# Starting two of eight down-projection blocks inside the quantization loop, and loading down weights from GpSimd

**Profile.** The page is one execution under the profiler, slowest core; times in us unless marked ns, Lnnn a source line. Parts: engine busy times, 40 slices in busy tenths (PEclk is TensorE's granted clock), DMA queues, the critical chain, the costliest instruction groups (busy, mean ns, idle before and its releaser), DMA issues.

```text
span 4492.8 us, 29787 instructions; the slowest of 8 cores (4476.6 to 4492.8 us)
## 1 busy us (share of the span) xinstructions
PE 2808.4 (63%) x8156; PEld 796.2 (18%) x8156; DVE 1676.8 (37%) x2470; ACT 1074.7 (24%) x1183; POOL 222.3 (5%) x405
## 2 busy tenths in 40 slices
PE   7369014888888888888888871108347436725824
PEld 1124001111111111111111110003113212302311
DVE  0442653333332323333232324674613532541550
ACT  0100024333232323322223321122401311330340
POOL 0000000111110101110011100000000000000000
PEclk9679555666666666666666665559679768868957
DMA  5332841111110111111111113213123213313402
GB/s 207 123 70 35 307 139 27 43 42 43 42 43 21 48 38 42 43 43 36 28 43 43 43 55 122 74 65 117 45 75 117 71 56 104 102 37 97 129 14 87
DMA packets 209158, 327.37 MB, mean 73 GB/s; under 512 B 135985, under 2 KB 136242, under 8 KB 194658
## 3 DMA queue, kind: packets, MB, share of 16 engines
q1 hardware_dynamic: 172882, 268.82, 18.9%
q0 software_dynamic: 36112, 56.65, 5.1%
HBM read 289.68 MB, written 42.01 MB: 74 GB/s over the span
## 4 chain that ended last, share of the span: by engine, by line
PE 53%; DVE 24%; DMA 12%; ACT 6%; issue 4%; DVEq 1%; SPq 1%; ACTq 0%; POOL 0%; POOLq 0%
PE sps L725 11%; PE sps L718 11%; PE dps L1305 6%; PE avps L762 5%; PE dops L766 4%; PE avps L758 4%; DMA td<-ternd 4%; PE bcps L784 2%; DVE drow L776 2%; DVE drow L779 2%; DVE gq L1254 2%; DVE vq L1266 2%; DMA tu<-ternu 2%; PE gps L1158 2%; DVE gpb L1172 1%
## 5 line engine op out<-in xcount | busy, mean ns | idle before, releaser
L734 ACT ACTIVATE PT<-sps 128x1024 bf16<-128x1024 f32 x512 | 524.8, 1025 | 466.0 <-PE sps L725 465.9
L1305 PE MATMUL dps<-gq,td 128*128 128x512 bf16 x1024 | 288.4, 451 | 533.1 <-DVE gq L1254 286.9
L718 PE MATMUL sps<-c,onesb 1*128 1x512 bf16 x1024 | 523.4, 612 | 9.4 <-DMA c<-C8h 8.7
L725 PE MATMUL sps<-Qc,Kc 64*128 64x512 bf16 x1024 | 527.8, 617 | 0.0
L779 DVE RECIPROCAL drow<-dops 1x512 f32<-1x512 f32 x32 | 107.1, 3345 | 630.0 <-PE dops L766 630.0
L1158 PE MATMUL gps<-hA,tg 128*128 128x512 bf16 x1024 | 247.9, 386 | 87.6 <-DMA tu<-ternu 50.7
L776 DVE RECIPROCAL drow<-avps 1x512 f32<-1x512 f32 x32 | 107.3, 3352 | 414.8 <-PE avps L758 414.8
L784 PE MATMUL bcps<-drow,onecf 1*128 1x512 f32 x128 | 108.0, 936 | 238.6 <-DVE drow L776 119.5
L762 PE MATMUL avps<-PT,Vc 128*64 128x512 bf16 x512 | 243.0, 475 | 21.1 <-ACT PT L734 21.1
L788 ACT ACTIVATE bcsb<-bcps 128x512 bf16<-128x512 f32 x64 | 38.2, 597 | 909.2 <-PE bcps L784 909.2
L1162 PE MATMUL ups<-hA,tu 128*128 128x512 bf16 x1024 | 243.6, 381 | 0.0
(11 more groups left out here) (166 smaller groups left out, 2645.7 us busy)
## 6 DMA issues: line engine op xcount, KB each, us to landing
tg<-terng SPq DMA_DIRECT2D x128, 256.0 KB, 2.9
tu<-ternu SPq DMA_DIRECT2D x128, 256.0 KB, 3.2
td<-ternd SPq DMA_DIRECT2D x32, 1024.0 KB, 6.1
wmb<-wmod SPq DMA_DIRECT2D x8, 2048.0 KB, 8.7
xs<-xT SPq DMA_DIRECT2D x16, 1024.0 KB, 5.3
mb<-wgT SPq DMA_DIRECT2D x8, 2048.0 KB, 9.4
mb<-wuT SPq DMA_DIRECT2D x8, 2048.0 KB, 8.7
mb<-wdT SPq DMA_DIRECT2D x8, 2048.0 KB, 9.0
```

What stands on the lines that cost most here:

```text
L718: p.inc(TE.matmul(sps[sp][:, n2 * 512:(n2 + 1) * 512], onesb[0:1, :], cb[0:1, cs:cs + 512], start=True, stop=False), eT)
L725: p.inc(TE.matmul(sps[sp][:, n2 * 512:(n2 + 1) * 512], lhsT, Qc[bp:bp + 64, q0:q0 + 512], start=False, stop=True, tile_position=(bp, 0)), eT)
L734: p.inc(S.activation(PT[hb][:, kt * 1024:(kt + 1) * 1024], sps[sp], AF.Exp, scale=0.125), eS)
L1305: p.inc(TE.matmul(dps[buf], tdc[buf][:, oc * 128:(oc + 1) * 128], gqb[:, oc * 512:(oc + 1) * 512], start=(oc == 0), stop=(oc == 31)), eT)
```

**Starting point.**

| | before |
|---|---|
| median of 2 runs | 4501.6 us (4498.51 to 4504.7) |
| profiled execution, its own time | 4494.36 us |
| profiled execution, span of its slowest core | 4492.8 us |
| spans of the eight cores | 4476.6 to 4492.8 us |
| mean granted TensorE clock | 0.685 to 0.687 |
| TensorE matmul busy | 2808.4 us (63%) |
| VectorE busy | 1676.8 us (37%) |
| ScalarE busy | 1074.7 us (24%) |
| GpSimd busy | 222.3 us (5%) |

**Computes.**

```python
def _act_quant(x):
    scale = 127.0 / jnp.clip(jnp.max(jnp.abs(x), axis=-1, keepdims=True), 1e-05)
    xq = jnp.clip(jnp.round(x * scale), -128.0, 127.0) / scale
    return x + jax.lax.stop_gradient(xq - x)
def _bitlinear(x, w):
    return jnp.einsum('bsi,oi->bso', _act_quant(x), _weight_quant(w))
gate = jax.nn.silu(_bitlinear(x, w_gate))        # 1024 -> 4096
up = _bitlinear(x, w_up)                         # 1024 -> 4096
return _bitlinear(gate * up, w_down)             # 4096 -> 1024
...
x = x + gb * _L0_ffn_ref(h, L0_ffn_w_gate, L0_ffn_w_up, L0_ffn_w_down)
```

**Change tried.** For each group of tokens, the weight loads of blocks 0 and 1 are issued before the quantization loop. Inside the loop, once chunk oc-1 of `gqb` has been emitted, so are its two matmuls into the two `dps` banks. Blocks 2 to 7 keep their loop of 32 matmuls. All eight weight loads are issued by GpSimd (`G`, its software queue) in place of SyncE (`Y`); residual loads and stores stay on SyncE. The arithmetic and the order of accumulation within a block are unchanged.

```diff
--- before.py
+++ after.py
@@ -1246,6 +1246,17 @@
             p.inc(V.tensor_copy(gmbt, bc2), eV)
             bc2_read = p.cnt[eV]
             tok_scales = p.cnt[eV]
+            dtoks = {}
+            for d_ in (0, 1):
+                kkd = tg * 8 + d_
+                if kkd >= 2:
+                    p.wait(G, "G", eT, devac.get((kkd - 2, "mm"), 0))
+                for s_ in tern_streams:
+                    if s_[2] == "d":
+                        p.wait(G, "G", s_, tok_terns[s_])
+                dtoks[d_] = p.dma(G, "G", "dd%d" % d_, tdc[d_],
+                                  ternd[:, d_ * 4096:(d_ + 1) * 4096])
+
             def emit_qstt(oc_):
                 b2_ = oc_ % 2
                 qk_ = tg * 32 + oc_
@@ -1255,6 +1266,21 @@
                                              bq2b[b2_], g1m[:, 0:1], aq2b[b2_],
                                              ALU.mult, ALU.add), eV)
                 qs_tok[qk_] = p.cnt[eV]
+
+            def emit_dmm(oc_):
+                for d_ in (0, 1):
+                    kkd = tg * 8 + d_
+                    if oc_ == 0:
+                        p.wait(TE, "T", "dd%d" % d_, dtoks[d_])
+                        if kkd >= 2:
+                            p.wait(TE, "T", eV, devac.get((kkd - 2, "ev"), 0))
+                    p.wait(TE, "T", eV, qs_tok[tg * 32 + oc_])
+                    p.inc(TE.matmul(dps[d_], tdc[d_][:, oc_ * 128:(oc_ + 1) * 128],
+                                    gqb[:, oc_ * 512:(oc_ + 1) * 512],
+                                    start=(oc_ == 0), stop=(oc_ == 31)), eT)
+                if oc_ == 31:
+                    for d_ in (0, 1):
+                        devac[(tg * 8 + d_, "mm")] = p.cnt[eT]
             for oc in range(32):
                 b2 = oc % 2
                 qk = tg * 32 + oc
@@ -1279,34 +1305,34 @@
                 qb_tok[qk] = p.cnt[eS]
                 if oc >= 1:
                     emit_qstt(oc - 1)
+                    emit_dmm(oc - 1)
             emit_qstt(31)
+            emit_dmm(31)
             tok_gqtg = p.cnt[eV]
             for d in range(NDC):
                 buf = d % 2
                 kk = tg * 8 + d
-                dds = "dd%d" % buf
                 dxr = "dxr%d" % buf
-                if kk >= 2:
-                    p.wait(Y, "Y", eT, devac.get((kk - 2, "mm"), 0))
-                for s_ in tern_streams:
-                    if s_[2] == "d":
-                        p.wait(Y, "Y", s_, tok_terns[s_])
-                tok_wdd = p.dma(Y, "Y", dds, tdc[buf],
-                                ternd[:, d * 4096:(d + 1) * 4096])
+                if d >= 2:
+                    dds = "dd%d" % buf
+                    p.wait(G, "G", eT, devac.get((kk - 2, "mm"), 0))
+                    tok_wdd = p.dma(G, "G", dds, tdc[buf],
+                                    ternd[:, d * 4096:(d + 1) * 4096])
                 if kk >= 2:
                     p.wait(Y, "Y", eV, devac.get((kk - 2, "ev"), 0))
                 tok_x2d = p.dma(Y, "Y", dxr, x2g[buf],
                                 x2tmp[d * 128:(d + 1) * 128, ts0:ts0 + 512])
-                p.wait(TE, "T", dds, tok_wdd)
-                p.wait(TE, "T", eV, tok_gqtg)
-                if kk >= 2:
+                if d >= 2:
+                    p.wait(TE, "T", dds, tok_wdd)
+                    p.wait(TE, "T", eV, tok_gqtg)
                     p.wait(TE, "T", eV, devac.get((kk - 2, "ev"), 0))
-                for oc in range(32):
-                    p.inc(TE.matmul(dps[buf], tdc[buf][:, oc * 128:(oc + 1) * 128],
-                                    gqb[:, oc * 512:(oc + 1) * 512],
-                                    start=(oc == 0), stop=(oc == 31)), eT)
-                tok_dmm = p.cnt[eT]
-                devac[(kk, "mm")] = tok_dmm
+                    for oc in range(32):
+                        p.inc(TE.matmul(dps[buf],
+                                        tdc[buf][:, oc * 128:(oc + 1) * 128],
+                                        gqb[:, oc * 512:(oc + 1) * 512],
+                                        start=(oc == 0), stop=(oc == 31)), eT)
+                    devac[(kk, "mm")] = p.cnt[eT]
+                tok_dmm = devac[(kk, "mm")]
                 p.wait(V, "V", eT, tok_dmm)
                 p.wait(V, "V", dxr, tok_x2d)
                 p.wait(V, "V", eV)
```

**Effect.** Run time went down by 6.7%.

The changed kernel took 4194.5 us (median of 11 runs, 4188.7 to 4235.3) against 4501.0 us (median of 10 runs, 4489.9 to 4548.7) before: ratio 0.9331, 95% interval 0.9302 to 0.9359, so 6.7% faster, some 306 us. The profiled execution took 4214.2 us with a span of 4212.6 us on its slowest core, core 3; the profile before is of core 2.

A forecast was written before the change was run, and what follows sets the result against it. Bounds per group: VectorE in quantization, then TensorE and weight loads in turn. Down stage 1 + 10 + 6 x 8.8 + 2 = 66 us in place of 131, 260 us less for four groups: 4240 us, range 4190 to 4295.

The forecast's parts named there:

- the wait that it named: Down projection before the change: TensorE waits 28 times for a weight load, 8.8 us each, 246.2 us in all.
- The change puts 64 of the 256 matmuls, 17.6 us, into the quantization loop: Quantization loop: two matmuls fit per 2.2 us chunk with room, leaving about 1 us of them behind the last chunk.
- forecast: about 10: Down stage, block 2: its load starts only when blocks 0 and 1 end together, so about 10 us stay exposed.
- The wait ahead of block 1: Down stage: the change removes this wait for a weight load.
- those from block 4 on: Down stage: loads estimated at 7 to 9 us run under the previous block's 8.8 us, hidden or sticking out by 1 us.
- 6 x 8.8 us: Down stage, blocks 2 to 7: six blocks at 8.8 us each within the group's sum of 66 us.
- a lower granted clock once TensorE has fewer pauses: Down stage, clock 0.78 before: named as something that can take some gain back; no size given.
- The end of the stage: End of each group (scaling, store, first gate load): stays as it was; the group's sum ends with 2 us.
- The way to no gain: GpSimd's queue: six late loads per group at 20 us and more put the stage at 130 us, kernel about 4500 us.
- The 17.4 us of the one 2 MB load: GpSimd's queue: time needed for 2 MB, given as reason that block 2's load stays exposed, about 10 us.

**Why the prediction was right, and where it was off.**

**Direction and size.** Forecast were 4240 us, a range of 4190 to 4295, and 66 us per down stage in place of 131. Measured were 4194.5 us and 56.4 us in place of 133.6. The time lies inside the range, but only 4.5 us above its fast end, less than the noise: the interval of the ratio, 0.9302 to 0.9359, is 4187 to 4212 us. The direction was right, and so was the wait that it named, for weight loads that stand behind the scaling and the store on SyncE; the size was 45 us too cautious, so that the range held by a narrow margin.

**The main cause of the gain is the order of the issues, not the interleaving.** The prediction counted both and did not rank them. Before, SyncE ran in program order: store of block d, which waits for VectorE, then the weight load of block d+1. The trace before shows it for block 1 (start us, length us, engine, line, operation, idle time before it and its releaser):

```profile
3277.51 0.69 DVE L1316 TENSOR_TENSOR ob<-dps,gmbt 128x512 f32<-128x512 f32 x1 [8.75 <-PE dps L1305]
3278.30 0.75 DVE L1319 SCALAR_TENSOR_TENSOR ob<-ob,gbv,x2g 128x512 f32<-128x512 f32 x1
3279.14 0.34 SPq L68 DMA_DIRECT2D outT<-ob  x1
3279.52 0.43 SPq L68 DMA_DIRECT2D td<-ternd  x1
...
3285.75 8.47 PE L1305 MATMUL dps<-gq,td 128*128 128x512 bf16 x32 [8.48 <-DMA td<-ternd]
```

So each 1 MB load (6.1 us) began only when the block before it was scaled, and TensorE stood still 28 times for 8.8 us, 246.2 us in all. With only the order on SyncE changed, and everything left behind the quantization loop, the kernel took 4206.9 us: 294 of the 306 us. With the loads moved to GpSimd alone it took 4218.4 us, 283 us. With the interleaving alone it took 4418.4 us, 83 us, and the waits for the weights still added up to 229.9 us in 24 pieces.

**"The change puts 64 of the 256 matmuls, 17.6 us, into the quantization loop" held, but it is worth little once the loads are in time.** The quantization took 70.8 us before and 70.7 us after. But blocks 0 and 1 now end together at the end of that loop, so the load of block 2 cannot start earlier and stays bare for 7.5 us in the first group of the slowest core and 6.3 us in the mean of all cores and groups (forecast: about 10), and the start of TensorE at the low clock moves from block 0 to block 2. On top of the loads from GpSimd, the interleaving made the down stage 5.9 us shorter (62.3 to 56.4), 24 us in all. Against the kernel that changes only SyncE's order (60.2 us, 4206.9 us) the whole change is 12 us faster; the intervals of the two ratios (0.9302 to 0.9359 and 0.9297 to 0.9403) overlap, so that the times alone do not show this difference, and the shorter stage speaks for it.

**The wait ahead of block 1, and those from block 4 on, went as forecast.** What was left of waits for down weights was 29.4 us on the slowest core, most of it block 2, four times.

**The mis-sized term was "6 x 8.8 us" for the matmuls of blocks 2 to 7.** They took 44.9 us in the mean of all cores and groups (44.4 us in the first group of the slowest core) in place of 52.8. The 8.8 us were a block with a clock that had fallen to 0.50, the 1.2 GHz level, in the pause before it; the forecast took it over although it removed the pause. Among what could take gain back it even named "a lower granted clock once TensorE has fewer pauses", which has the sign wrong. In the same stage the clock rose from 0.78 to 0.88, and to 0.97 with the loads in time and nothing interleaved. That this is the clock's doing was tried by itself. With every pause of the kernel before filled by 38 useless matmuls, blocks fell from about 8.8 to 7.07 us and the kernel took 4465.5 us, ratio 0.9899 (0.9866 to 0.9933).

Per group, in the means of all cores and groups, that term gave 7.9 us more than forecast, 32 us of the 45 by which the forecast was too high. The waits for weights, 7.4 us in place of 10, are another 10 us. A further 10 come from the stage before, which lasted 133.6 us and not the 131 that the forecast read off one window of one core. The end of the stage, 3.0 us in place of 2, and the gate and up stages (1.0 us longer each) take 7 back.

The Trainium skill has a rule that bears on this term, page "TensorE: Matmul & The Clock Gate", section "HAM oscillation — how this bites in real kernels": where each tile's work is shorter than the wait for the next tile's data, TensorE falls to half rate and starts every tile at half rate. The trace before agrees in the falls, seven to 0.50 in a group; the work of a block there, 8.4 to 9.4 us, was about as long as the wait and not clearly shorter. What a block behind no pause takes is shown by the trace after: 27.8 us for the last four of a group, 6.9 us each.

**The way to no gain, "if each of its six late loads per group took 20 us and more", did not happen.** The 1 MB load took 6.3 us from GpSimd's queue and 5.9 to 6.1 us from SyncE's. The 17.4 us of the one 2 MB load on that queue was no guide to it; that load also changes the type on the way, and it landed in 14.4 us in the profile after.

**Where the two ways to bring the loads in time differ, and what stays open.** With the loads issued by GpSimd (4218.4 us, down stage 62.3) the stage is 2.1 us longer than with SyncE's order changed (4206.9 us, 60.2); the intervals of the ratios overlap. The traces say where the 2.1 us lie, as means of all cores and groups. The last scaling starts 1.2 us after the last matmul in place of 0.3, because the last residual load lands late; the gaps between matmuls of over 0.3 us, where weights are waited for, add up to 0.9 us in place of 0.3; and 0.7 us are matmuls, nearly all of it the last group of cores 2 and 3, which ran at a clock of 0.81. That clock is no effect of the queue as far as these runs show, since it comes and goes between executions. The late residual load shows in three groups of four (1.5 us in the mean) and is nearly absent in the last (0.3 to 0.5 us), behind which no weight loads follow; so it goes with the loads for the next group that GpSimd issues there, but whether and how they delay it is not shown. The interleaving on top of the better order on SyncE was not tried.

**What to carry to other kernels.**

When an engine waits for a load, look at what stands ahead of that load in the program order of the engine that issues it. Here a prefetch with two buffers was written down and did not happen, because a store that waits for VectorE came first; moving a few lines gave nearly all that the larger restructuring gave. Issue a load at the moment its buffer comes free, ahead of anything that waits for later work. And when pauses of TensorE are to go, price the matmuls behind them at the clock of a stretch without pauses: the gain is the pause plus what the clock gives back.

**What the runs showed of the hardware.**

- With 28 useless matmuls in each pause of the kernel before, TensorE was busy for 6.2 us of the pause and idle for 2.4 us. The granted clock still fell to 0.50 for the first 3 us of the next block, which took 8.6 us. With 38 of them the idle rests in the stage shown were 0.6 to 1.7 us, the clock stayed at 1.00, the 2.4 GHz level, and 32 matmuls took 7.07 us.
- Dense matmuls do not always get the full clock. In the profiled execution after the change, cores 2 to 5 ran most of the attention's Q, K and V projections at 0.81, a third value between the two levels, in a stretch that the change does not touch. The other four cores did not, and no core of the profile before shows 0.81 anywhere; cores 0, 1, 6 and 7 had it in the last group's down stage after, whose six blocks took 49 to 52.6 us there in place of 43 to 45. The same stretch, after on core 3 and before on core 2:

```profile
279.00:474.00 195.00, 189.11 (x715) 77.77 (x713) 35.63 (x23) 15.02 (x8) 12.24 (x14) 0.81 0.26 33
```

```profile
279.00:474.00 195.00, 162.14 (x737) 72.38 (x734) 51.18 (x27) 15.02 (x8) 13.12 (x15) 0.92 0.38 73
```

  On cores 2 and 3 the first group's quantization began 33 and 42 us later than before (3231.1 and 3235.8 us against 3197.8 and 3193.4), and 32 and 39 us of that were there at the end of the projections. This is why the spans of the two profiles differ by only 280 us, and the feed-forward part, in the mean of all cores, by 306.5.
- Matmuls in pairs, one pair in each 2.2 us chunk of the quantization, did not raise the clock: after the change a quantization of 71.0 us ran at 0.50 throughout, with TensorE busy for 31.4 us. It cost nothing, since a pair takes 1.0 us even at that clock.
